# A ternary feed-forward whose inner values are turned a round later, with its bias added on TensorE and its scaling on VectorE

**Trace summary.** How to read it: one execution, slowest core, us unless ns; L and a number is a source line. 1 busy time by engine, 2 the same in 40 slices (tenths; PEclk the granted TensorE clock), 3 DMA queues, 4 the chain that set the end, 5 groups by cost and what they waited for, 6 DMA issues and landing times. The chain is left out here.

```text
span 1162.1 us, 27867 instructions
## 1 busy us (share of the span) xinstructions
PE 1001.1 (86%) x9206; PEld 818.7 (70%) x9206; DVE 895.2 (77%) x2536; ACT 740.6 (64%) x2782; POOL 275.2 (24%) x539
## 2 busy tenths in 40 slices
PE   3899978578999976667999988999998998789997
PEld 3788855256777753545777767999998886667775
DVE  4898989886888868995777764756664798789996
ACT  2787877668888868886777763211221454579996
POOL 2354550011222202433222210000000221423331
PEclk8999999768999997888999997999999899899999
DMA  7440000000000000004222000000000110000000
GB/s 236 107 151 18 14 1 1 1 15 10 15 14 14 10 2 0 0 1 109 74 83 77 14 2 1 1 0 0 0 1 1 33 33 10 1 15 14 14 14 19
DMA packets 44668, 32.67 MB, mean 28 GB/s; under 512 B 16424, under 2 KB 43696, under 8 KB 44592
## 3 DMA queue, kind: packets, MB, share of 16 engines
q1 hardware_dynamic: 44592, 31.72, 9.4%
HBM read 23.32 MB, written 2.10 MB: 22 GB/s over the span
## 5 line engine op out<-in xcount | busy, mean ns | idle before, releaser
L834 ACT ACTIVATE L1a_pr<-L1a_scores,L1a_nm 128x128 f32<-128x128 f32 x256 | 93.1, 417 | 4.4 <-DVE L1a_nm L911 3.7
L834 ACT ACTIVATE L2a_pr<-L2a_scores,L2a_nm 128x128 f32<-128x128 f32 x256 | 90.8, 393 | 5.4 <-DVE L2a_nm L911 5.4
L834 ACT ACTIVATE L0a_pr<-L0a_scores,L0a_nm 128x128 f32<-128x128 f32 x256 | 90.9, 394 | 1.9 <-DVE L0a_nm L911 1.9
L834 ACT ACTIVATION_READ_ACCUMULATOR L1a_pr<-L1a_scores,L1a_nm 128x1 f32 x256 | 65.3, 255 | 0.0
L911 DVE TENSOR_REDUCE L2a_nm<-L2a_scores 128x4 f32<-128x512 f32 x64 | 42.2, 683 | 24.6 <-PE L2a_scores L680 24.6
L1952 PE MATMUL L2f_inner<-L2f_taT,L2f_loraBT 128*128 128x128 f32 x512 | 59.7, 275 | 0.9 <-DVE L2f_hs L2104 0.9
L2024 ACT COPY L2f_xTb<-L2f_xT 128x256 f32<-128x256 f32 x16 | 6.3, 409 | 84.5 <-PE L2f_inner L1941 84.5
L1941 PEld LDWEIGHTS L2f_inner<-L2f_xTb,L2f_wiT 128*128 128x128 f32 x512 | 58.3, 192 | 1.5 <-ACT L2f_loraBT L1908 1.1
L834 ACT ACTIVATION_READ_ACCUMULATOR L0a_pr<-L0a_scores,L0a_nm 128x1 f32 x256 | 59.4, 232 | 0.0
L1941 PE MATMUL L2f_inner<-L2f_xTb,L2f_wiT 128*128 128x128 f32 x512 | 58.6, 275 | 0.9 <-ACT L2f_loraBT L1908 0.9
L834 ACT ACTIVATION_READ_ACCUMULATOR L2a_pr<-L2a_scores,L2a_nm 128x1 f32 x256 | 59.3, 232 | 0.0
(11 more groups left out here) (615 smaller groups left out, 3165.6 us busy)
## 6 DMA issues: line engine op xcount, KB each, us to landing
setup_ctx_nat<-in_ctx SPq DMA_DIRECT2D x4, 512.0 KB, 5.5
x_all<-in_x SPq DMA_DIRECT2D x1, 2048.0 KB, 12.5
L0a_ctxT<-ctxT_all SPq DMA_DIRECT2D x16, 128.0 KB, 2.0
L_ffn_w_w<-in_L_ffn_w SPq DMA_DIRECT2D x2, 1024.0 KB, 7.1
L1a_ctxT<-ctxT_all SPq DMA_DIRECT2D x16, 128.0 KB, 2.0
L2a_ctxT<-ctxT_all SPq DMA_DIRECT2D x16, 128.0 KB, 2.0
L3a_mem<-in_ctx SPq DMA_DIRECT2D x16, 128.0 KB, 2.0
out<-x_all SPq DMA_DIRECT2D x16, 128.0 KB, 1.7
```

The lines of the kernel that those rows point to most:

```text
L834: ex = act.activation(pr[q.s][:, j, h, :], S[j][:, h * P:h * P + P], ACT.Exp, bias=nm[q.s][:, j, h:h + 1], scale=-1.0, accum_out=ls[q.s][: ...
```

**Timings so far.**

| what | value |
|---|---|
| median of 3 runs | 1165.85 us (1165.04 to 1166.3) |
| the profiled execution's own time | 1163.85 us |
| its span | 1162.1 us |
| mean granted TensorE clock, as a share of full speed | 0.942 |
| the section `bitlinear_ffn`, first PE work to the next section's | 433.5 to 535.4 us |

**Computes.**

```python
def rmsnorm(x):
    return x * jax.lax.rsqrt(jnp.mean(x * x, axis=-1, keepdims=True) + 1e-5)
def act_quant(x):
    scale = 127.0 / jnp.clip(jnp.max(jnp.abs(x), axis=-1, keepdims=True), 1e-05)
    return jnp.clip(jnp.round(x * scale), -128.0, 127.0) / scale
def bitlinear(x, w, b):          # w: rounded to -1, 0, 1 times a mean
    return jnp.einsum('bsd,fd->bsf', act_quant(rmsnorm(x)), weight_quant(w)) + b
h = jax.nn.gelu(bitlinear(x, w1, b1), approximate=False)
y = bitlinear(h, w2, b2)
...
x = x + _L1_ffn_ref(_layernorm(x, axis=-1), L1_ffn_w1, L1_ffn_b1, L1_ffn_w2, L1_ffn_b2)
```

**Modification.** What it does, engine by engine:

- The bias b1 is loaded as a column, split on POOL into three bf16 parts at the end of the attention before (class `BiasRows`), and turned by PE with the weights (10 lots instead of 8). In each round DVE makes the reciprocal of `dequant` (`inverse`), POOL splits it into parts in five chained steps (`split`), PE turns these (`AT`), DVE copies them to SBUF (`inverse_rows`), and PE adds bias times inverse to `hidden` by one more matmul of 512 columns for each bank. The gelu then reads `hidden` from PSUM and applies `dequant` as its scale, in two halves of 512 a stream; `take_h` and `hp` are gone.
- DVE, not ACT, scales and rounds `h` to `hs`, in the round in which `h` was made; it is turned a round later, as the first work of PE.
- DVE prepares the pair three ahead (`far`) at the round's end; its wait for POOL's work stands there and ahead of the copy of `inverse_rows`.
- All roots are taken on POOL by one power instruction (`RootOnPool`) instead of steps on DVE, ACT and POOL. The first pair's statistics are handled ahead of those of the other 14 sequences.
- On PE the product with `w2T` is moved ahead of the turning of `xs` and the product with `w1T`, and those two wait for the gelu of the pair before, which reads the same banks.

```diff
+    def pool(self, pool, g, out, base, src, scale, eps, n):
+        pool.tensor_scalar(base, src, scale, eps, ALU.mult, ALU.add).then_inc(self.s_base, 1)
+        pool.wait_ge(self.s_base, n)
+        pool.tensor_tensor(out, base, g.minus_half[:, 0:1].to_broadcast(list(base.shape)), ALU.pow
+                           ).then_inc(self.s, 1)
...
@@ POOL, section start @@
+                pool.memset(a6[:, :], 0.0).then_inc(s_split, 1)
+                for n, (lo, hi) in enumerate(((0, NS), (NS, NB))):
+                    pool.wait_ge(ln.s_aggr, n + 1)
+                    root_ln.pool(pool, g, ln.rstd[:, lo:hi, 0], base[:, lo:hi], ln.mv[:, lo:hi, 1], 1.0, LN_EPS, n + 1)
+                    pool.wait_ge(s_ms, 2 * n + 2)
...
+                    root_x.pool(pool, g, root[:, lo:hi], base[:, lo:hi], ms[:, lo:hi], 1.0, 1e-5, n + 1)
...
+                for n in range(TURNS + 2):
+                    if n >= 2:
+                        dequant(Pair(NS * (n - 2), n - 1))
+                    if n < TURNS:
+                        split(Pair(NS * n, n + 1))
+                        add_b2(Pair(NS * n, n + 1))
@@ ACT, a round @@
-                            act.wait_ge(s_fac[1], old.v)
-                            act.activation(hs[s][:, :], hh[s][:, :], ACT.Identity, bias=g.magic[:, 0:1],
-                                           scale=fac[:, 1, s:s + 1]).then_inc(s_scaled[1][s], 1)
...
-                            act.activation(hh[s][:, :], hp[s][:, :], ACT.Gelu).then_inc(s_gelu[s], 1)
+                            for m in range(2):
+                                ins = act.activation(hh[s][:, m * BANK:(m + 1) * BANK], H[s][m][:, :], ACT.Gelu,
+                                                     scale=deq0[:, bass.ds(cur.b(s), 1)])
+                            ins.then_inc(s_gelu[s], 1)
@@ DVE, a round @@
-                    for m in range(2):
-                        dve.wait_ge(s_h_ps[s][m], q.v)
-                        dve.scalar_tensor_tensor(out=hp[s][:, m * BANK:(m + 1) * BANK], in0=H[s][m][:, :],
-                                                 scalar=deq[:, 0, s:s + 1], in1=w["b1"][:, m * BANK:(m + 1) * BANK],
-                                                 op0=ALU.mult, op1=ALU.add).then_inc(s_h[s][m], 1)
...
+                        dve.wait_ge(s_aT_ps, nxt.v)
+                        if cur:
+                            for s in range(NS):
+                                dve.wait_ge(s_h_ps[s], cur.v)
+                        dve.tensor_copy(aT[:, :], AT).then_inc(s_aT, 1)
...
+                            dve.tensor_scalar(hs[s][:, :], hh[s][:, :], fac[:, 1, s:s + 1], MAGIC, ALU.mult, ALU.add
+                                              ).then_inc(s_scaled[1][s], 1)
@@ PE, a round @@
+                            pe.wait_ge(s_qT[0][s], nxt.v)
+                            for m in range(2):
+                                cols = slice(m * BANK, (m + 1) * BANK)
+                                pe.matmul(H[s][m][:, :], aT[:, :], b1T[s][:, cols], start=True, stop=False)
+                                for c in range(DC):
+                                    mm = pe.matmul(H[s][m][:, :], xqT[s][:, c, :], w1T[:, c, cols],
+                                                   start=False, stop=(c == DC - 1))
+                            mm.then_inc(s_h_ps[s], 1)
```

More of the change, by code:

```diff
@@ L1592, in bitlinear_ffn @@
                 for c in range(DC) for f in range(0, FC, 4)]
+        lots += [([bias.rows[s][:, m, :] for m in range(FC)], b1T[s][:, :].rearrange("p (m n) -> p m n", m=FC))
+                 for s in range(NS)]
         lots += [([w2q[:, c, (f + m) * P:(f + m + 1) * P] for m in range(4)], w2T[:, f:f + 4, c * P:c * P + P])
@@ L1709, in take_h @@
[L1709 to L1716 removed]
+                    dve.reciprocal(fac[:, k, :], tmp[:, k, :]).then_inc(s_fac[k], 1)
@@ new lines, in dequant @@
+                def dequant(q, nxt):
+                    dve.scalar_tensor_tensor(out=deq0[:, q.pair], in0=tmp[:, 0, :], scalar=wmean[:, 0:1],
+                                             in1=root[:, q.pair], op0=ALU.mult, op1=ALU.mult).then_inc(s_deq, 1)
+                    dve.wait_ge(s_deq, q.v)
+                    if nxt:
+                        dve.wait_ge(s_split, SPLIT * nxt.v + 1)
+                    apart(dve, g)
+                    dve.reciprocal(inv[:, :], deq0[:, q.pair]).then_inc(s_inv, 1)
@@ L1766, in step @@
                             dve.bn_stats(g.stats[:, old.b(s), :], g.x[:, old.b(s), :])
-                    if cur:
-                        for s in range(NS):
-                            dve.wait_ge(s_sq[s], cur.v)
-                        rs1.vector(dve, ss[:, :], 1.0 / F, 1e-5, cur.v)
+                    if far:
+                        prepare(far, nxt)
+                        if not nxt:
+                            mean_squares(1, NS, NB)
+                            dve.wait_ge(root_x.s, 1)
+                        if nxt and not cur:
+                            dve.wait_ge(root_x.s, 2)
+                        dequant(far, nxt)
+                statistics(0, 0, NS)
+                dve.tensor_copy(dw[:, :], wmean[:, 1:2].to_broadcast([P, NS])).then_inc(s_w2, 1)
+                for s in range(NS):
+                    dve.memset(g.pad[0:1, s:s + 1], 0.0).then_inc(s_x[s], 1)
+                mean_squares(0, 0, NS)
+                statistics(1, NS, NB)
                 sweep_four(dve, step)
@@ L1774, in _ @@
             def _(pe):
-                for k in range(len(lots)):
-                    for m in range(4):
-                        mm = pe.transpose(flat[k][:, :].bitcast(BF16)[:, m * P:m * P + P],
-                                          lots[k][0][m], g.identb[:, :])
+                for k, (sources, _) in enumerate(lots):
+                    if k == DC * 2:
+                        bias.wait(pe)
+                    if k >= 8:
+                        pe.wait_ge(s_t_sb, k - 7)
+                    for m, src in enumerate(sources):
+                        mm = pe.transpose(flat[k % 8][:, :].bitcast(BF16)[:, m * P:m * P + P], src, g.identb[:, :])
                     mm.then_inc(s_t_ps, 1)
```

271 lines of the change are left out of this document (164 added, 107 removed).

**Effect.** Run time went down by 1.1%.

The changed kernel takes 1153.9 us (median of four runs, 1149.8 to 1157.8) against 1166.1 for the kernel before (1165.0 to 1168.0): ratio 0.989, 95% interval 0.986 to 0.991. Predicted were 1155.4. Profiled was the fastest of the runs, 1149.81 us; its page gives a span of 1148.1 us and

A forecast was written before the change was run, and what follows sets the result against it. DVE's work was taken to set the round. Terms -10.3 - 1.4 - 1.5 + 0.5 and +2.2 for the clock made -10.5: 1153.35 for the profiled execution, 1155.4 us as median; likeliest case 1151 to 1159.

The forecast's parts named there:

- five middle rounds: Rounds from 456.00 to 512.06: each falls from 11.33 to 9.16 us, five take 45.8 against 56.06, -10.3 us.
- seventh to eighth round: Step of 9.41 us in which DVE has no `far`; ACT's work decides, 8.0 us, so -1.4 us.
- tail: Last round: `hs` follows the factor on DVE directly and ends 2.1 us sooner, of which -1.5 us is kept.
- start and first step: Section's start: POOL's wide powers and the split behind them make it dearer, +0.5 us (bounds -1.5 and +2).
- allowance for the clock: Half a round's worth of PE at low clock, for cold start, end and one fall: +2.2 us (bounds 0 and 5).
- DVE's sum: DVE's steps in a middle round, with terms removed and added, go from 11.33 to 9.16 us.
- `xn` beside POOL: DVE's `xn`, 775 ns beside POOL's addition of b2, falls to 418 once that moves: -0.71 us a round for two.
- the rival that it stays slow: DVE's `xn` stays slow because POOL's power lands beside it: +3.6 us, 1159.0; chance 0.10.
- The rival of `hs` meeting POOL: DVE's `hs` slowed beside POOL: 1.29 us more a round, +6.5 over five, 1162.5 us; chance 0.07.
- POOL late for the inverse: DVE waits 1 us a round at the copy of `inverse_rows`: +6 us, 1161.4; chance 0.08.
- PE at the low clock: PE becomes the bound: each round at 1.2 GHz costs 4.4 us more, all six 1179.6 us; chance 0.08.
- The ring of 8.6 us: Chain of dependent work through ACT and PE in a round: 8.6 us, staying under DVE's 9.16.

The follow-up runs named there:

- experiment 3: Kernel before with one wait altered, so POOL's additions of b2 run later, beside `hp` and not `xn`: 1163.3 us, ratio 0.996; section 95.95 us against 101.9.
- experiment 4: Changed kernel with POOL's additions of b2 made to wait, so that they run beside DVE's new `hs`: 1158.0 us, ratio 0.991; section 92.7 us, round 9.36.
- 9: Changed kernel with one useless 128x256 instruction (280 ns) a round more on DVE: 1155.5 us, ratio 0.992; section 91.9 us, round 0.30 us longer.
- experiment 2: Changed kernel with the scaling of `h` to `hs` put back from DVE to ACT: 1168.2 us, ratio 1.001; section 100.05 us.
- experiment 7: Changed kernel with the loop over the middle rounds written out on ACT, DVE and PE: 1151.1 us, ratio 0.985; section 87.35 us, round 8.30.
- experiment 6: Changed kernel with PE turning `xs` ahead of the inverse at the first pair only: 1155.1 us, ratio 0.990; section 88.8 us.
- experiment 5: Changed kernel with the first pair's inverse formed and split ahead of POOL's second wide power at the start: 1150.3 us, ratio 0.986; section 86.8 us.

**Why the prediction was right.**

Forecast and measurement in the section (us, between the two profiles):

| step of the sum | forecast | measured |
|---|---|---|
| five middle rounds | -10.3 | -10.31 |
| seventh to eighth round | -1.4 | -1.62 |
| tail | -1.5 | -1.91 |
| start and first step | +0.5 | +1.93 |
| allowance for the clock | +2.2 | in the rows above |
| sum | -10.5 | -11.91 |

**The bound.** That DVE's instructions in their order are the round held before (experiment 3) and after the change (4 and 9): each time the round moved by what DVE's work did. It holds only while ACT has less to do: with `hs` on ACT the round is ACT's 10.08 us (experiment 2).

**DVE's sum.** 9.16 us were forecast and a full-clock round has 8.92. The terms one by one, as steps from start to start: `hs` +1.37 (forecast 1.43), the copy +0.13 (0.22), the inverse +0.20 (0.30), `xn` -0.84 (-0.71, experiment 3: -0.83). Together that is 0.38 us under the forecast; small steps around them took back 0.14. `xn` was undersized because the 775 ns taken for it are the mixed mean; twice 818 less 406 is 0.82. The five rounds agree to 0.05 us (45.75 for 45.8) only because two errors cancel, which is luck: four rounds were 0.24 or more shorter each than forecast, and the first lasted 10.38, 1.46 more than its neighbours, with DVE waiting for the gelu behind a cold PE. That is the part of the clock's price that can be read off here; I had put 2.2 apart for the whole section.

**`xn` beside POOL.** Right as to cause, and 0.13 us too small in size; the rival that it stays slow did not come. It was not the arithmetic of the change that won it but where POOL's addition came to stand.

**The rival of `hs` meeting POOL.** It did not come (762 ns). Its price, 1.29 us a round, was too high: 0.44 by experiment 4.

**POOL late for the inverse.** It was not, outside the start: no idle time ahead of the copy in seven of eight rounds.

**PE at the low clock.** From 465.25 on the clock was 1.00. The forecast that it stays up once the gap of 3.5 us is gone held in this kernel. "No fall of the clock without a long gap" did not hold in experiment 2. There a gap of 2.08 us stands in every round, and behind one of them the clock fell: the same 16 products took 1.92 us in the round before and 3.40 in this one, and the round 11.32 at 0.85.

```profile
486.66 1.92 PE L1920 MATMUL L1f_h_turned<-L1f_w2T,L1f_hqT 128*128 128x256 bf16 x16 [2.08 <-ACT L1f_hqT L1734]
...
496.74 3.40 PE L1920 MATMUL L1f_h_turned<-L1f_w2T,L1f_hqT 128*128 128x256 bf16 x16 [2.08 <-ACT L1f_hqT L1734]
```

**ACT.** Forecast 7.95 us of work, measured 8.16. The ring of 8.6 us through ACT and PE, which I had put close under DVE's time, was too long: experiment 7 runs rounds of 8.30.

**The start**, the step most mis-sized: +0.5 forecast, +1.9 measured. The powers were right (2.58 us for an estimate of 2.5). "The split of the first pair behind them" had the right place too. Left out was that PE takes the turn of the inverse ahead of the turn of `xs`, so that x waited for POOL as well. At the first reduction that made 15.9 us after the section's start for the forecast 15.1, and experiment 6, which turns x first, has 15.1. The other 0.6 us lie in the step behind it, 8.51 us at a granted clock of 0.68 for the forecast 7.9; its cause is open. The rest of the 3.0 us in experiment 5 is POOL's powers ahead of the split, which the forecast had counted.

**The tail.** Right in size (-1.91 for -1.5), and mostly by luck. As forecast, `hs` ended 4.9 us into the last round instead of 6.9. But PE began to turn it only 0.4 us sooner (5.4 us into the round for 5.8), since before it could begin when the first of the two was done, and now it waits for the addition to x. The other 1.5 us are PE's speed: 0.76 was granted in this stretch before and 1.00 now. Experiment 3 leaves `hs` where it was, has a clock of 1.00 there, and its tail is 1.45 us shorter. The forecast counted the clock as a cost alone; here it gave something back.

**The rest of the total.** The profile had put 2.0 us between its execution and the median of before. After the change that gap is 4.1 us, since the profiled execution was the fastest of its kernel; so the forecast for the profiled execution (1153.35) is 3.5 us off, and the one for the median 1.5. By medians the gain is 12.2 and 11.3 us in two sets, by section 11.9.

**What to carry over.**

When one in-order engine has no idle time in a steady round, add up its steps from start to start and believe the sum; the same list tells what a collision with another engine costs, and moving one wait may win as much as a rewrite. Look at the start of a section by itself, engine by engine in queue order: a wide small operation ahead of the first pair's chain, and a turn that must wait for it ahead of one that need not, cost up to 3 us there and nothing in the later rounds. Before a duration enters a sum, look whether it is a mean of two kinds, as the 775 ns were. Where the rest of a program varies by several us from run to run, judge a change by the length of its own section in the trace.

**What the runs showed of the hardware.**

- POOL's power costs by its width: 0.55 us for one value a partition, 0.73 for two, 2.58 for 14, about 0.155 us a value.
- POOL needs 1222 ns for 128x256 with two factors from memory and one source, but 725 ns to add two such sources.
- Two instructions of DVE and POOL that collide have the lengths of turns taken: 753 and 1231 ns for the same `hs`, and 818 ns for an `xn` of 406 behind an addition that kept its 729.
- A loop turn with computed positions cost 0.61 us in a round of 8.92; written out, the code showed no wait for instructions.
- PE's clock fell behind one gap of 2.08 us and not behind the same gap in the rounds beside it; in the last round 0.76 or 1.00 was granted to the same work, 1.45 us apart.
- The granted clock after a start near 0.65 came back at moments that differ by a round between like programs, worth 1 to 3 us of the section.
